# Self-attention maxima: four bias rows written by VectorE instead of one row filled by transfers, with the exponentials at a fixed five slots after the maxima

**Trace summary.** How to read it: one execution, slowest core, us unless ns; L and a number is a source line. 1 busy time by engine, 2 the same in 40 slices (tenths; PEclk the granted TensorE clock), 3 DMA queues, 4 the chain that set the end, 5 groups by cost and what they waited for, 6 DMA issues and landing times.

```text
span 390.2 us, 4790 instructions; the slowest of 8 cores (378.3 to 390.2 us)
## 1 busy us (share of the span) xinstructions
PE 300.4 (77%) x1592; PEld 176.8 (45%) x1592; DVE 250.3 (64%) x417; ACT 182.1 (47%) x345; POOL 202.0 (52%) x195
## 2 busy tenths in 40 slices
PE   0147995776549795873989989999896989998991
PEld 0125883563327573442444643434331322765760
DVE  1299542251983977585979479888880020597985
ACT  1445432152734455550102478888775677524310
POOL 8356533333683776997103268678512242265672
PEclk9999898796698879596555599999997896999998
DMA  7960986869676435874014536495697300000002
GB/s 148 281 234 1 226 237 175 199 180 239 164 165 160 134 84 161 191 161 128 19 46 160 152 97 194 129 235 146 187 248 206 107 30 29 29 2 0 29 0 81
DMA packets 38919, 52.63 MB, mean 135 GB/s; under 512 B 7489, under 2 KB 20993, under 8 KB 38605
## 3 DMA queue, kind: packets, MB, share of 16 engines
q1 hardware_dynamic: 34063, 43.52, 40.9%
q10 hardware_dynamic: 4832, 8.82, 9.9%
HBM read 32.00 MB, written 7.57 MB: 101 GB/s over the span
## 4 chain that ended last, share of the span: by engine, by line
PE 30%; DVE 22%; DMA 15%; POOL 9%; SPq 8%; ACT 7%; issue 7%; ACTq 1%; POOLq 0%; DVEq 0%
PE bank L1233 5%; PE bank L1191 5%; PE bank L1223 4%; DMA sa_kst<-sa_part_kl 4%; DVE xa_mneg L1273 4%; PE bank L1633 4%; PE bank L95 3%; POOL fw_raw L1435 3%; DMA sa_qst<-sa_mrow 3%; DMA sa_lora_raw_a<-lora_a 3%; ACT xa_prob L1086 3%; PE bank L97 2%; PE bank L96 2%; SPq L317 2%; DMA inv<-xa_sums 1%
## 5 line engine op out<-in xcount | busy, mean ns | idle before, releaser
L1273 DVE TENSOR_REDUCE xa_mneg<-bank 128x1 f32<-128x512 f32 x128 | 80.6, 680 | 9.6 <-PE bank L1233 9.2
L1086 ACT ACTIVATE xa_prob<-bank 128x512 f32<-128x512 f32 x128 | 68.6, 607 | 23.9 <-PE bank L1223 23.6
L1435 POOL TENSOR_TENSOR fw_raw<-fw_raw,fw_mag 128x512 f32<-128x512 f32 x40 | 48.1, 1204 | 33.3 <-DVE fw_mag L1448 33.3
L1233 PE MATMUL bank<-xa_kst,xa_qst 63*128 63x512 f32 x128 | 52.0, 541 | 3.2 <-DVE xa_mneg L1273 2.2
L1223 PE MATMUL bank<-xa_qst,xa_kst 64*128 64x512 f32 x128 | 46.1, 519 | 8.3 <-DMA xa_qst<-xa_mrow 4.5
L1223 PEld LDWEIGHTS bank<-xa_qst,xa_kst 64*128 64x128 f32 x128 | 18.4, 198 | 45.1 <-ACT xa_prob L1086 30.9
L606 DVE TENSOR_REDUCE sa_mneg<-bank 128x2 f32<-128x512 f32 x32 | 21.7, 682 | 24.8 <-PE bank L545 24.7
L1191 PE MATMUL bank<-xa_prob,xa_v 128*32 128x512 f32 x256 | 37.4, 658 | 0.0
L415 ACT ACTIVATE sa_prob<-bank 128x512 f32<-128x512 f32 x32 | 18.9, 595 | 37.1 <-PE bank L534 34.3
L1233 PEld LDWEIGHTS bank<-xa_kst,xa_qst 63*128 63x128 f32 x128 | 24.2, 224 | 20.6 <-DVE xa_mneg L1273 17.2
L1569 POOL TENSOR_TENSOR ff_total<-ff_prod,ff_mag 128x512 f32<-128x512 bf16 x16 | 23.4, 1462 | 17.6 <-DVE ff_mag L1662 17.6
(11 more groups left out here) (184 smaller groups left out, 606.0 us busy)
## 6 DMA issues: line engine op xcount, KB each, us to landing
fw_raw<-wg ACTq DMA_DIRECT2D x32, 256.0 KB, 4.9
wg_rounded<-fw_mag SPq DMA_DIRECT2D x32, 128.0 KB, 3.4
ff_wg<-wg_rounded SPq DMA_DIRECT2D x32, 128.0 KB, 3.5
xa_kst<-xa_part_k SPq DMA_DIRECT2D x24, 128.0 KB, 3.9
xa_qst<-xa_part_q SPq DMA_DIRECT2D x24, 128.0 KB, 3.0
sa_qst<-sa_part_qh SPq DMA_DIRECT2D x8, 256.0 KB, 4.9
sa_kst<-sa_part_kh SPq DMA_DIRECT2D x8, 256.0 KB, 6.2
fw_raw<-wo SPq DMA_DIRECT2D x8, 256.0 KB, 3.2
```

The lines of the kernel that those rows point to most:

```text
L1086: act.activation(prob[place[e]][:, :], banks[eb[e]][:, :], ACT.Exp, scale=X_SCALE)\
L1233: pe.matmul(banks[mb[m]][:, :], qst[u % 3][rows_of, n // 8, t * P:(t + 1) * P], kst[u % 3][rows_of, n // 8, :], start=True, stop=True).the ...
L1273: dve.tensor_reduce(mneg[:, u % 2, column:column + 1], banks[mb[m]][:, :], AX.X, ALU.max, negate=True).then_inc(s_mfree, 1)
L1435: pool.tensor_tensor(raw[:, :], raw[:, :], fmag[i % MADE][:, :], ALU.add).then_inc(s_fs, 1)
```

**Old kernel.**

| | before |
|---|---|
| median of 3 runs | 390.97 us (390.32 to 392.39) |
| profiled execution | 392.04 us |
| its span, slowest core (2) | 390.2 us |
| spans of the 8 cores | 378.3 to 390.2 us |
| TensorE matmul busy | 300.4 us (77%) |
| VectorE busy | 250.3 us (64%) |
| ScalarE busy | 182.1 us (47%) |
| GpSimd busy | 202.0 us (52%) |
| transfer of the maxima in the chain that ended last | 3% of the span |

**Reference program.**

```python
# 16 batches, 256 rows, width 512; 16 heads of 32
q = _split(lora_linear(x, Wq, bq, Bq, Aq))
k = _split(lora_linear(x, Wk, bk, Bk, Ak))
v = _split(lora_linear(x, Wv, bv, Bv, Av))
scores = jnp.einsum('bhqd,bhkd->bhqk', q, k) * SCALE      # SCALE = 32 ** -0.5
attn = jax.nn.softmax(scores, axis=-1)
out = jnp.einsum('bhqk,bhkd->bhqd', attn, v)
...
x = _layernorm(x + lora_linear(out, Wo, bo, Bo, Ao))
x = _layernorm(x + _L0_xattn_ref(x, ctx_2048, ...))
x = _layernorm(x + _L0_ffn_ref(x, w_gating, w_linear))
```

**Patch.** The key stacks get four rows (96 to 99) instead of one: row 96+j is one in the columns of head j and zero elsewhere. The query stacks get four rows too, and VectorE writes them straight from PSUM: for each item, the maxima of all four heads on four partitions, copied to the columns of each of the four heads. The one-hot key row of a head picks its own maximum. The transfers from ScalarE's queue and the small tile are gone; the transpose is made in two pieces of 4x128 instead of one of 8x128; VectorE makes two copies (4x256 and 4x768) instead of one of 8x128. The second pass over the scores is 100 rows deep. One GpSimd copy makes the one-hot rows in the first key stack instead of three memsets, and transfers take them to the other three. The exponentials start five slots after the maxima in both batches, so that the first batch moves by one slot and the second by three, with all that is counted from them; the self attention has three slots fewer.

```diff
-SELF_MAX_AT, SELF_EXP_AFTER, SELF_BIAS_AT = 7, (6, 8), 5
+SELF_MAX_AT, SELF_EXP_AFTER, SELF_BIAS_AT = 7, (5, 5), 5
+SELF_CONSTANTS = 6
-    mrow = r.sb("sa_mrow", [SG * CC, 2, P], F32R)
-    STACKED = (96, 96, 96, 112)
+    STACKED = (96, 112, 112, 112)
+    ROWS = slice(3 * SDH, 3 * SDH + SG)
-    s_row = [s.sem(f"row{n}") for n in range(2)]
+    s_row = s.sem("row")
 # sync
-        sp.dma_start(pad_dram[XPAD - 1:XPAD], kst[1][96:97].bitcast(F32)).then_inc(s_zero, 16)
+        sp.dma_start(pad_dram[XPAD - 1].rearrange("j (s n) -> (j s) n", n=SDH), ones[0:SG * COLS // SDH, :])\
+          .then_inc(s_zero, 16)
+        for u in (1, 2):
+            sp.dma_start(kst[u][ROWS].bitcast(F32), kst[0][ROWS].bitcast(F32)).then_inc(s_st[u], 16)
...
             if slot == 2:
-                wait.wait_ge(s_zero, 64)
                 wait.wait_ge(s_xl, DC)
-                sp.dma_start(kst[3][96:97].bitcast(F32), pad_dram[XPAD - 1:XPAD]).then_inc(s_st[3], 16)
+                sp.dma_start(kst[3][ROWS].bitcast(F32), kst[0][ROWS].bitcast(F32)).then_inc(s_st[3], 16)
 # gpsimd
-                                           *((k[96:97].bitcast(F32), 1.0) for k in kst[:3])]):
+        pool.tensor_copy(kst[0][ROWS], ident[ROWS, 3 * SDH:3 * SDH + SG].broadcast_to([SG, SG, COLS])).then_inc(s_cst, 1)
 # scalar
-            for i, _ in now(slot - 1, TURN_AT):
-                b, u = divmod(i, SG)
-                wait.wait_ge(s_mfree, m_at[i, "turn"] + 1)
-                for t in range(CC):
-                    act.dma_start(qst[u][96:97, :, b * L + t * P:b * L + (t + 1) * P].bitcast(F32),
-                                  mrow[SG * t:SG * (t + 1), i % 2, :].bitcast(F32)).then_inc(s_row[i % 2], 16)
-                        wait.wait_ge(s_st[u - 1], 96)
+                        wait.wait_ge(s_st[u - 1], STACKED[u - 1])
 # tensor
-                wait.wait_ge(s_row[i % 2], 32 * (i // 2 + 1))
+                wait.wait_ge(s_row, i + 1)
+                if n:
+                    wait.wait_ge(s_mfree, m_at[i, "turn"] + 1)
-                                     kst[u][0:97, n, b * L + t * P:b * L + (t + 1) * P],
-                                     qst[u][0:97, n, b * L:(b + 1) * L], start=True, stop=True)
+                                     kst[u][0:ROWS.stop, n, b * L + t * P:b * L + (t + 1) * P],
+                                     qst[u][0:ROWS.stop, n, b * L:(b + 1) * L], start=True, stop=True)
...
-                pe.transpose(mb[m % 2][0:SG * CC, 0:P], mneg[:, i % 2, :], ident[:, :]).then_inc(s_mb, 1)
+                for t in range(CC):
+                    last = pe.transpose(mb[m % 2][0:SG, t * P:(t + 1) * P], mneg[:, i % 2, SG * t:SG * (t + 1)],
+                                        ident[:, :])
+                last.then_inc(s_mb, 1)
 # vector
-                wait.wait_ge(s_row[i % 2], 32 * (i // 2))
-                dve.tensor_copy(mrow[:, i % 2, :], mb[m % 2][0:SG * CC, 0:P]).then_inc(s_mfree, 1)
+                b, u = divmod(i, SG)
+                row = mb[m % 2][0:SG, 0:L].rearrange("p (o n) -> p o n", o=1)
+                dve.tensor_copy(qst[u][ROWS, 0:1, b * L:(b + 1) * L], row).then_inc(s_row, 1)
+                dve.tensor_copy(qst[u][ROWS, 1:SG, b * L:(b + 1) * L], row.broadcast_to([SG, SG - 1, L]))\
+                   .then_inc(s_mfree, 1)
```

More of the change, by code:

```diff
@@ L318, in stack @@
                              part[name + parts[r]][:, :].bitcast(F32)).then_inc(s_st[u], 16)
-        wait.wait_ge(s_cst, 8)
+        wait.wait_ge(s_cst, SELF_CONSTANTS)
         for half in range(2):
@@ L347, in gpsimd @@
             .then_inc(s_cst, 1)
-        for n, (tile, value) in enumerate([(ones[:, :], 1.0), (mhalf[:, :], -0.5), (inv[:, :], 0.0),
-                                           *((k[96:97].bitcast(F32), 1.0) for k in kst[:3])]):
+        for n, (tile, value) in enumerate([(ones[:, :], 1.0), (mhalf[:, :], -0.5), (inv[:, :], 0.0)]):
             wait.wait_ge(s_cst, n + 2)
             pool.memset(tile, value).then_inc(s_cst, 1)
-        wait.wait_ge(s_cst, 8)
+        wait.wait_ge(s_cst, SELF_CONSTANTS - 1)
+        pool.tensor_copy(kst[0][ROWS], ident[ROWS, 3 * SDH:3 * SDH + SG].broadcast_to([SG, SG, COLS])).then_inc(s_cst, 1)
+        wait.wait_ge(s_cst, SELF_CONSTANTS)
         for n in MERGE:
```

**Outcome.** New time over old: 1.0244, so slower.

The changed kernel took 400.41 us (median of 4 runs, 399.06 to 403.44) beside 391.24 us for the kernel before (median of 4 runs, 390.32 to 392.39): a ratio of 1.0244, 95% interval 1.0179 to 1.0308. It is slower by 2.4%, where 384 us was forecast.

A forecast was written before the change was run, and what follows sets the result against it. The prediction took transfers of the maxima to hold TensorE's order of work: 19.0 us removed, less 5 for copy waits, about 3 for VectorE and about 4 for GpSimd's rounding, leaves 7 us, so 384 us, range 376 to 391 us.

The forecast's parts named there:

- the idle time of TensorE for the transfers: Between about 75 and 156 us, the second pass over the scores sat idle 19.0 us in six waits for the maxima.
- The step that failed first: Self attention, one slot for transpose and copy: about 0.6 us of new wait for each item, 5 us in all.
- The second step that failed: Self attention: 19.0 us of transfer waits removed, less 5, about 3 and about 4 us, leaving 7 us.
- the two estimates behind it: VectorE's new copies of 256 and 768 columns, estimated from the maxima at 0.34 and 1.02 us; 8.7 us more for eight items.
- The term for the end of the self attention: End of self attention: about 4 us given back, as GpSimd's weight rounding holds it and TensorE's 8.0 us wait lengthens.
- The prediction's way to a slower kernel: Second batch's exponentials meet nearly full VectorE, GpSimd's rounding eats the saving: about 394 us; slower by over 0.5% with 0.11.
- The 3 us set aside for a nearly full VectorE: Self attention, VectorE nearly full from 125 to 150 us (22.18 of 25 us): about 3 us given back.
- a gain to reach the end: Cross attention and feed-forward block, unchanged on TensorE and VectorE, were expected to pass on the gain, 7 us.

**Why the prediction was wrong.**

The main cause of the slower time is the distance between maxima and exponentials, not the copies. With the distances put back to six and eight slots and the copies kept, the kernel took 390.48 us, a ratio to the kernel before of 0.9975 (0.9931 to 1.0019), where the changed kernel had 1.0244 (1.0179 to 1.0308): 1.0244 / 0.9975 = 1.027, so the distances cost 2.7% (1.9 to 3.5% by the intervals), about 10 us, and all of the loss. And the kernel before, with its transfers, became slower by 3.3% (2.6 to 4.0%) when only the second batch's distance went from eight to six slots.

The stages, as the mean of the eight cores in one profiled execution of each kernel (us):

| | before | changed | copies, old distances |
|---|---|---|---|
| start to the first transpose of the maxima | 66.1 | 65.8 | 65.1 |
| first to eighth transpose | 78.3 | 90.4 | 77.1 |
| eighth transpose to the last sums of exponentials | 21.9 | 14.0 | 21.3 |
| last sums to the last residual addition | 13.1 | 18.1 | 13.6 |
| all that is behind it | 202.7 | 205.3 | 208.3 |
| span | 382.0 | 393.6 | 385.4 |

The shorter distances did what they were meant to do in one place: behind the last transpose 7.9 us were saved. But the transposes themselves were spread over 12.2 us more, the end of the self attention took 5.1 us more, and the rest 2.6 us more.

**What bounds the kernel there.** The prediction took the idle time of TensorE for the transfers, up to 19.0 us, as the thing to remove. The waits were real (12.2 to 19.0 us on the eight cores), but the prediction read them alone. In the second batch the kernel before had four slots between the transpose of an item's maxima and its second pass, and TensorE used them for other items. There the transfers cost little: on the slowest core only 3.5 of the 19.0 us, in two waits, lay behind 120 us. The change gave that slack away.

**The step that failed first.** The prediction allowed 0.6 us of new wait for each item, 5 us in all, for the copies. The trace shows 13.5 us in six waits, up to 3.6 us each, and another 2.5 to 3.6 us, by core, of waits for the maxima ahead of the transposes (6.1 to 8.6 us on core 6). The copy takes 0.417 us, but in the longest of these waits it begins about 3 us after the transposes are done, because VectorE does a reciprocal of 1.74 us, two steps of weight rounding and the next item's maxima first. The prediction priced the instruction and left out the queue ahead of it. With the reciprocal moved one slot later the wait fell from 13.5 to 7.5 us and the time to a ratio of 1.0119 (1.0053 to 1.0184). The first batch's one slot costs as well: with the first batch alone left at five and the second put back to eight, the ratio was 1.0108 (1.0032 to 1.0184), since the first batch's residual addition, statistics and a reciprocal then stand ahead of the last maxima of the second batch, whose transpose waits 5.2 us.

**The second step that failed.** The prediction counted 19.0 us of removed transfer waits as gained, less deductions. With the old distances back TensorE waits for the copies for nearly nothing, and yet the kernel is not clearly faster. On core 6 the eight transposes take 76.5 us with the transfers and 76.5 us without them. There was a lead, of 6.3 us by the third item (30.3 us from the first transpose before, 24.1 us with the copies and the old distances), and 4.2 us of it were lost by the fourth, as TensorE waited 4.4 us for a weight of cross attention. (A wait of 3.4 us for the key stack lay just ahead of the third transpose; the lead is what was left after it.) On the mean of the eight cores the lead went from 7.2 to 2.2 us in the same place. Busy time from 80 to 90 us on core 6, first of the kernel before, then of the kernel with the copies and the old distances (TensorE, weight loads, VectorE, ScalarE, GpSimd; the last three columns are the granted clock, the DMA share and GB/s):

```profile
80.00:90.00 10.00, 4.53 (x29) 2.96 (x31) 3.97 (x8) 2.94 (x5) 2.77 (x4) 0.81 1.08 275
```

```profile
80.00:90.00 10.00, 6.20 (x55) 4.22 (x54) 8.02 (x12) 4.79 (x10) 4.48 (x4) 0.96 1.05 248
```

TensorE and VectorE got ahead in that stretch (6.20 us busy in place of 4.53, 8.02 in place of 3.97), but the 16 DMA engines are full in both. The load of that weight is issued on core 6 at 84.3 us before and at 85.6 us with the copies:

```profile
L930 SPq DMA_DIRECT2D xa_wraw_o<-xWo x1: 469/469/469, 84.3 to 84.3; - x1
```

```profile
L936 SPq DMA_DIRECT2D xa_wraw_o<-xWo x1: 867/867/867, 85.6 to 85.6; - x1
```

The cores do not start this stage at the same time, so the first transpose of each core is the fair zero. Counted from it, the issue stood at 20.5 us on the mean of the eight cores before (20.0 to 21.5) and at 18.4 us with the copies (17.3 to 19.3), 2.1 us earlier. But the weight landed at 27.9 us before (26.4 to 29.8) and at 27.8 us with the copies (26.3 to 28.3), no earlier: it took 7.3 us from issue to landing before and 9.4 us now. The Trainium skill, "DMA: Bandwidth & Descriptors", section "Issuing engines are not separate DMA queues", states that transfers issued by different engines end up on the same 16 DMA engines and interleave. The trace agrees: from 80 to 98 us on core 6 the two busiest queues, of two issuing engines, took 83.0% and 17.0% of the time of the 16 engines before, together all of it. The removed transfers were 2 KB each, beside loads of 256 KB, so taking them off ScalarE's queue made little room there. What remained of the lead on core 6 was given back in the later items: the last four transposes took 35.2 us, before 33.1 us. Doubling the wide copy cost about 2 us (0 to 1.2% by the intervals) for 7.5 us of VectorE; by proportion the 8.7 us of the copies cost some 3 us, an estimate, so they account for a part of the missing gain and not for most of it.

**The end of the self attention.** The prediction set aside about 4 us there, for rounding of weights on GpSimd that would make TensorE wait longer. The stretch from the last sums to the last residual addition did grow, by 5.1 us on the mean of the eight cores and from 12.4 to 18.1 us on core 6. It follows the second batch's distance: with that alone back at eight slots it is 12.4 us again on core 6. But TensorE's longest wait for GpSimd there did not grow (6.3 us, before 6.4 us on core 6). The 5.7 us are rounding ahead of three instructions: on VectorE ahead of the last reciprocal (1.3 us more than before), on GpSimd ahead of the multiplication by it (2.3 us more), and on VectorE ahead of the residual addition (2.1 us more). The last of them, in VectorE's order, first of the kernel before and then of the changed kernel:

```profile
173.57 0.69 DVE L619 TENSOR_TENSOR x_rows<-bank,x_rows 128x512 f32<-128x512 f32 x1 [2.45 <-PE bank L97]
```

```profile
180.40 1.64 DVE L1421 TENSOR_TENSOR fw_mag<-fw_raw,fw_mag 128x512 bf16<-128x512 f32 x1 [1.05 <-POOL fw_raw L1441]
181.96 0.68 DVE L625 TENSOR_TENSOR x_rows<-bank,x_rows 128x512 f32<-128x512 f32 x1
```

The product that the addition needs was done at 173.5 us before and at 179.8 us in the changed kernel. With five weight roundings moved out, 2.5 us of the stretch went away, and the change of time was within the noise.

**What was right, and what was luck.** The copies cost 8.7 us in all, as forecast, but the two estimates behind it missed in opposite directions and cancelled: 0.34 us was 0.417 us, and 1.02 us was 0.941 us. The term for the end of the self attention had about the right size, and only in part the right engine. The prediction's way to a slower kernel named the second batch's nearer exponentials, but let them meet a nearly full VectorE, at 394 us. VectorE was in fact less busy there than before, 16.92 of 25 us from 125 to 150 us, and 22.18 us before (slowest cores). The round trip between the two engines cost the time, and the kernel took 400.41 us. The 3 us set aside for a nearly full VectorE were not measured apart.

**Behind the self attention.** The prediction expected a gain to reach the end, as nothing behind the self attention was changed. With the old distances back, the last residual addition stood at 173.7 to 182.7 us on the eight cores in the profiled execution, before at 175.1 to 184.5 us, a lead of 2.2 us on the mean. The rest then took 208.3 us on the mean, before 202.7 us; on the slowest core, which had 391.5 us, 213.9 us, before 203.2 us on the same core, at a mean granted clock of 0.834 in place of 0.871. This execution was the longest of ten, but a lower clock is there in the others too: the mean of all cores was 0.864 in the ten runs of this kernel and 0.875 in thirteen runs of the kernel before. Why it is lower is open.

**What to carry to other kernels.**

When a change shortens the way between two engines, do not move the consumer nearer in the same step. Price the round trip in the order in which both in-order queues will do it, with everything that stands ahead of the short instruction: here a copy of 0.417 us was waited for up to 3.6 us at a time, and 13.5 us in all. And before an idle time is counted as a gain, look for what the engine will meet next if it comes there earlier. Here that was a load that landed no earlier, and TensorE waited 4.4 us for it where it had waited for the transfers.

**What the runs showed of the hardware.**

A wait of TensorE can cost more than its own length, as this one did. Granted clock and busy time of the changed kernel on core 6 around the longest wait for a copy, 3.59 us up to 130.86 us (columns: TensorE, weight loads, VectorE, ScalarE, GpSimd, then the granted clock, the DMA share and GB/s):

```profile
122.00:127.00 5.00, 3.87 (x46) 2.50 (x41) 2.67 (x6) 3.88 (x9) 2.33 (x3) 1.00 0.49 108
127.00:131.00 4.00, 0.41 (x3) 0.14 (x1) 3.97 (x6) 0.15 (x1) 2.13 (x3) 0.58 0.42 129
131.00:134.00 3.00, 3.00 (x9) 2.54 (x10) 2.97 (x5) 1.42 (x3) 2.77 (x3) 0.50 0.32 91
```

The clock was full (2.4 GHz) until TensorE sat idle, and half (1.2 GHz) in the 3 us that followed, in which TensorE was busy without a gap: a pair of matmuls of the first pass over the scores took 0.63 us (131.46 us), where such a pair took 0.40 us at the full clock (124.56 us on the same core). The Trainium skill, "TensorE: Matmul & The Clock Gate", section "What's actually happening", says that the throttled state is the default and that activity releases it; this stretch agrees.

VectorE's reciprocal is dear: 128x256 took 1.74 us, or 6.8 ns for a column, beside 0.68 us or 1.3 ns for a column of the maxima over 128x512. The Trainium skill, "VectorE: DVE Perf Modes", section "First, the fixed hardware budget", says that the reciprocal is an iterative division with a repeat count of eight on two of the slices. The measured ratio for a column, 5.1, agrees in that the reciprocal is far dearer; no run here shows the count. A copy on only four partitions is not cheap either: 4x768 took 0.941 us, and 4x256 took 0.417 us: 512 columns more cost 0.524 us, or 1.0 ns for a column, not far from the 1.3 ns of the maxima on all 128 partitions.
